# Attention and mixture-of-experts kernel: a new order of work at the border to the first shared phase, and other waits for two DMA streams

**Profile.** One profiled execution on the slowest core, in us unless ns is written; L12 is line 12 of the kernel. 1 busy time (PEld: TensorE's weight loads), 2 busy tenths in 40 slices (PEclk: granted clock), 3 DMA queues, 4 the chain that ended last, 5 costly groups with the idle time before them and its releaser, 6 DMA issues. The chain is left out here.

```text
span 986.6 us, 19001 instructions
## 1 busy us (share of the span) xinstructions
PE 942.4 (96%) x5222; PEld 838.2 (85%) x5223; DVE 518.3 (53%) x1026; ACT 333.0 (34%) x711; POOL 484.7 (49%) x345
## 2 busy tenths in 40 slices
PE   8999998999879989999999999999999999997998
PEld 5767876788779978999999999999999999986887
DVE  5646667988756543333333333333333333366796
ACT  4456553444114322233333333223333332321221
POOL 1136777772266672235545553455555522255660
PEclk9999999999889999999999999999999999998999
DMA  6749985573677757255525545544545422486872
GB/s 210 255 152 402 391 335 190 204 213 109 211 244 256 243 172 256 87 175 172 172 87 173 173 169 171 175 145 168 171 168 171 140 85 85 130 222 200 232 220 83
DMA packets 120645, 187.84 MB, mean 190 GB/s; under 512 B 13600, under 2 KB 71072, under 8 KB 117920
## 3 DMA queue, kind: packets, MB, share of 16 engines
q1 hardware_dynamic: 106704, 107.96, 33.5%
q0 software_dynamic: 13904, 79.44, 23.4%
HBM read 111.85 MB, written 75.50 MB: 190 GB/s over the span
## 5 line engine op out<-in xcount | busy, mean ns | idle before, releaser
L1047 PE MATMUL ps<-whi,xhi 128*128 (+1 forms) x896 | 301.7, 337 | 1.0 <-DVE xlo L1360 0.6
L1049 PE MATMUL ps<-whi,xlo 128*128 (+1 forms) x896 | 291.4, 325 | 0.0
L1048 PE MATMUL ps<-wlo,xhi 128*128 (+1 forms) x896 | 291.3, 325 | 0.0
L1047 PEld LDWEIGHTS ps<-whi,xhi 128*128 128x128 f32 x896 | 171.2, 191 | 1.9 <-issue 1.0
L1048 PEld LDWEIGHTS ps<-wlo,xhi 128*128 128x128 f32 x896 | 171.7, 192 | 0.0
L1049 PEld LDWEIGHTS ps<-whi,xlo 128*128 128x128 f32 x896 | 170.5, 190 | 0.0
L1344 DVE TENSOR_TENSOR hx<-ps,sg 128x352 f32<-128x352 f32 x112 | 58.7, 524 | 197.4 <-ACT sg L783 183.8
L783 ACT ACTIVATE sg<-ps 128x352 f32<-128x352 f32 x112 | 52.0, 465 | 325.9 <-PE ps L1049 290.5
L1366 DVE TENSOR_TENSOR hlo<-ps,hhi 128x384 fp32r<-128x384 f32 x112 | 62.3, 556 | 167.1 <-ACT hhi L826 165.8
L527 POOL CAST whi<-raw 128x2816 fp32r<-128x2816 f32 x16 | 40.6, 2535 | 216.5 <-PE ps L1049 216.5
L1099 PE MATMUL ps<-whi,hhi 128*128 (+1 forms) x333 | 132.2, 397 | 2.3 <-DVE hlo L1366 2.3
(11 more groups left out here) (187 smaller groups left out, 1431.9 us busy)
## 6 DMA issues: line engine op xcount, KB each, us to landing
raw<-wexp_in POOLq DMA_DIRECT2D x18, 2176.0 KB, 9.7
xslot_d<-zero SPq DMA_DIRECT2D x10, 2048.0 KB, 21.7
xg<-xslot_d SPq DMA_DIRECT2D x320, 64.0 KB
yslot_d<-ysb SPq DMA_DIRECT2D x80, 256.0 KB
xg<-xn_d SPq DMA_DIRECT2D x128, 64.0 KB
xq<-x_in SPq DMA_DIRECT2D x16, 256.0 KB, 3.5
gate_d<-gate_out SPq DMA_DIRECT2D x16, 256.0 KB, 2.7
yslot_d<-zero SPq DMA_DIRECT2D x2, 2048.0 KB, 18.4
```

The source lines that it names most:

```text
L1047: pe.matmul(ps[:, 2 + m, 0:INTER], xh, wh, start=(k == 0), stop=False)
L1048: pe.matmul(ps[:, 2 + m, 0:INTER], xh, wl, start=False, stop=False)
L1049: mm = pe.matmul(ps[:, 2 + m, 0:INTER], xl, wh, start=False, stop=(k == KT - 1))
```

**Old kernel.**

| what | value |
|---|---|
| median of 3 runs | 986.23 us (983.38 to 986.71) |
| the profiled execution, its time | 988.22 us |
| its span | 986.6 us |
| PE busy | 942.4 us (96%) |
| DVE busy | 518.3 us (53%) |
| ACT busy | 333.0 us (34%) |
| POOL busy | 484.7 us (49%) |

**Reference program.**

```python
x = x + xattn(layernorm(x), ctx, ctx, ...)           # 4 x 512 tokens of 512 values: retention-like attention, gate, projection
xt = layernorm(x)                                    # input of the feed-forward part
scores = softmax(xt @ Wg.T)                          # 16 experts in 4 groups
# the best 2 groups by their largest score, then the best 4 experts of a token in them
y = sum over its 4 experts of weight * (silu(xt @ W1[e]) * (xt @ W3[e])) @ W2[e]      # inner width 352
z = (silu(xt @ Ws1.T) * (xt @ Ws3.T)) @ Ws2.T        # shared expert, inner width 704, done as two halves of 352
return x + y + z
```

**Change tried.** On DVE the group selection of the second half of the tiles (`r_groups(1)`) goes ahead of the first silu product (`h_mult(0)`), the silu product of tile 1 goes ahead of `r_places`, and the low part of tile 2's input goes into the midst of `r_places`. On PE the first half of tile 1's up product goes ahead of the transposes of tile 0, waiting for silu instead of for the silu product, and its second half ahead of `route`; one more step of the loop is peeled (`ramp=3`). On GpSimd the scatter of tile t waits, for t from 1 on, for the up product of tile t+1 instead of tile t (the last tile's stays), and the gathers of tiles 4 to 7 also wait until the gather before has landed, as those of tiles 1 to 3 did.

```diff
--- before.py
+++ after.py
@@ -578,7 +578,7 @@
             for t in range(NT):
                 if t == XR:
                     pool.wait_ge(rt_slots, 2)
-                pool.wait_ge(mm1, 2 + t + 1)
+                pool.wait_ge(mm1, 2 + (min(t + 2, NT) if t else 1))
                 pool.wait_ge(scat_loaded[t % XR], 16 * (t // XR + 1))
                 if t >= 2:
                     pool.wait_ge(scattered[(t - 2) % XR], 16 * TOPK * ((t - 2) // XR + 1))
@@ -611,8 +611,8 @@
             for p in range(2):
                 hold(pool, y_stored[p], stored)
             for t in range(NT):
-                if 1 <= t < GR:
-                    pool.wait_ge(gathered[t - 1], 16 * TOPK)
+                if 1 <= t < 2 * GR:
+                    pool.wait_ge(gathered[(t - 1) % GR], 16 * TOPK * ((t - 1) // GR + 1))
                 if t >= GR:
                     pool.wait_ge(mm1, 2 + NT + NR + t - 2)
                     pool.wait_ge(comb, TOPK * (t - GR + 1))
@@ -1032,7 +1032,10 @@
                     p = r % 2
                     a, need = which(t, 2 + r)
                     pe.wait_ge(x_lo, base + t + 1)
-                    pe.wait_ge(h_ready, base + t)
+                    if 1 in halves:
+                        pe.wait_ge(h_ready, base + t)
+                    else:
+                        pe.wait_ge(silu, base + t)
                     if base == NT and type(t) is int and t == NR - 1:
                         pe.sem_inc(mm1, 1)
                         return
@@ -1131,13 +1134,13 @@
 
             def up_on(t, r, turn):
                 if type(t) is int and t == 1:
-                    up(0, first, (0,))(t, r, turn)
+                    up(0, first, (1,))(t, r, turn)
                     route()
-                    up(0, first, (1,))(t, r, turn)
                 elif type(t) is not int or t:
                     up(0, first)(t, r, turn)
 
-            pipeline(pe, NT, [(-1, down(0, first)), (0, tr_h(0)), (1, up_on)], ring=XG)
+            up(0, first, (0,))(1, 1, 0)
+            pipeline(pe, NT, [(-1, down(0, first)), (0, tr_h(0)), (1, up_on)], ring=XG, ramp=3)
             pe.wait_ge(rt_done, 1)
             stream(pe, [(NR, True, (down(NT, routed), tr_h(NT), up(NT, routed)), load_words),
                         (NT, True, (down(NT + NR, last), tr_h(NT + NR), up(NT + NR, last)), None)], (-1, 0, 1), XG)
@@ -1426,6 +1429,7 @@
                 step(dve.tensor_tensor(tc, ntile[:, 1, :, None].to_broadcast([P, E, E]),
                                        const[:, None, C_CAP:C_CAP + E].to_broadcast([P, E, E]), ALU.is_gt))
                 step(dve.tensor_reduce(ntile[:, 0, :], tc, AX, ALU.add))
+                x_low(0)(2, 2, 0)
                 step(dve.tensor_reduce(total[:, 0, 0:1], ntile[:, 0, :], AX, ALU.add))
                 step(dve.tensor_scalar(total[:, 1, 0:NL], const[:, C_TILE + NT * TOPK + 1:C_TILE + NT * TOPK + 2 * NL:2], total[:, 0, 0:1], None, ALU.is_ge))
                 step(dve.tensor_reduce(total[:, 0, 1:2], total[:, 1, 0:NL], AX, ALU.add))
@@ -1492,7 +1496,6 @@
                     return
                 if t == 1:
                     r_slots(0, XR)
-                    x_low(0)(2, 2, 0)
                     x_turn(0)(3, 3, 0)
                 if t == 2:
                     r_slots(XR, NT)
@@ -1564,9 +1567,9 @@
             pipeline(dve, NT, [(2, gate_ahead), (1, low_on), (0, stats_late), (0, norm_x1), (-1, norm_x2), (-3, between)], ramp=NT, ring=XR)
 
             r_beaten(1)
+            r_groups(1)
             dve.wait_ge(h_pad, 1)
             h_mult(0)(0, 0, 0)
-            r_groups(1)
             r_indices(1)
             r_experts(1)
             h_low(0)(0, 0, 0)
@@ -1599,7 +1602,7 @@
                         issued["comb"] += 1
                 return fn
 
-            pipeline(dve, NT, [(2, x_turn_on), (1, x_low_on), (0, route_1), (0, h_mult_on), (0, route_2), (-1, add_shared(0)), (0, h_low_on),
+            pipeline(dve, NT, [(2, x_turn_on), (1, x_low_on), (0, h_mult_on), (0, route_1), (0, route_2), (-1, add_shared(0)), (0, h_low_on),
                                (0, second_set), (0, expert_rows)], ramp=11, ring=XG)
             stream(dve, [(NR, True, (x_turn_r, None, x_low_r, None, h_mult(NT), None, None, h_low(NT), None), None),
                          (NT, False, (x_turn(NT + NR), combine(0), x_low(NT + NR), combine(1), h_mult(NT + NR), add_last, combine(2),
```

**Outcome.** Slower: a run takes 0.65% more time than it did.

The changed kernel takes 992.92 us (median of 13 runs, 990.24 to 995.64); the kernel before, run beside it, 987.1 us (13 runs). The ratio is 1.0065, with a 95% interval of 1.0044 to 1.0086. The forecast was 979.2 us with a range of 972 to 987 us. The profiled execution has a span of 995.6 us, against 986.6 us before; it took 997.16 us, more than any of the 13 runs, so the two traces lie 9.0 us apart where the medians lie 5.8 us apart.

What follows compares the result with a forecast made beforehand. The prediction took TensorE, busy 96% of the span, as the bound. From 986.2 us it subtracted 3 (border), 1 (fourth tile) and 3 (last shared phase) to give 979.2 us, range 972 to 987 us.

Steps and rivals of the forecast that it cites:

- the one on the gathers of the last shared phase: Last shared phase: spacing the gathers of tiles 4 to 7 leaves out part of a TensorE stall, 3 us gained.
- stall of 6.87 us: Last shared phase: TensorE's wait after three gathers issued without a pause; 3 us of it counted as gain.
- The strongest way to the other side: Last shared phase: gathers wait some 5.9 us, 10 us new waits against 4 us won, about 992 us; slower 0.14.
- 4 us won at the border: Within the slower case: the gain at the border, set against 10 us of new waits from the gathers.
- The border: Border: filling two TensorE waits and earlier selection remove up to 3.9 us, about 1 us returns; 3 us counted.
- The two waits: Border: TensorE's 1.38 us ahead of tile 0's transposes and 2.53 us for the selection, each filled by half an up product.
- 0.88 us came back at the next down product, where about 1 us had been expected: Next down product: about 1 us returns, as VectorE runs placement and first slots before tile 1's low part.
- they hardly bind for the first three tiles: Later scatter waits: hardly bind for the first three tiles, which GpSimd issues back to back anyway.
- 1 us in the fourth tile: Fourth tile: slots come about 1 us earlier, so TensorE's 5.43 us stall starts and ends earlier; 1 us gained.
- nothing from the routed phase: Routed phase: no gain or loss expected.

**Why the prediction was wrong.**

The forecast was 7 us faster, 979.2 us. The kernel became about 6 us slower, 992.92 us against 987.1 us. The step that failed is the one on the gathers of the last shared phase: it took the new landing waits as pure gain and put their cost at nothing.

**The gathers, the main cause.** The forecast counted 3 us of gain from spacing the gathers of tiles 4 to 7 (the first tile is tile 0), taken from a stall of 6.87 us on TensorE that followed three gathers issued without a pause. The change costs 7.67 us there (136.09 to 143.76 us from the first gather to the end). With the gather waits alone put into the kernel before, it takes 996.52 us against 988.66 us (ratio 1.0084, 1.0055 to 1.0113); with everything but them it takes 985.8 us (0.9965, 0.9941 to 0.9988). The mechanism: a gather has four parts and takes 5.1 to 5.4 us to issue. For tiles 5 to 7 it lands 3.3 to 3.5 us after the last part's instruction has ended (905.31 to 908.78, 914.15 to 917.44, 922.79 to 926.32 us). Chained to the landing of the one before, the gathers start 9.5 us apart on average. VectorE's program adds a gathered tile every 6.3 to 6.7 us where nothing holds it up, and these additions stand ahead of the silu products that TensorE waits for. So VectorE waits 11.2 us for tiles 5 to 7, where it did not wait for a gather before, and TensorE's waits from 865 us on rise from 12.1 to 18.2 us. The remaining 1.6 us of the 7.67 us is not in waits; TensorE's clock was 0.94 of full speed from 865 to 986 us, against 0.96 before. With the chain on all tiles VectorE waits 42.1 us, no stall behind a long run of gathers is left, and the kernel takes 1010.01 us against 988.04 us (ratio 1.0233). On tiles 1 to 3, which were chained before too, VectorE had no such wait. I read this as the lead that the ring of four places gives at the start; no run tests that reading.

The Trainium skill, "Perfetto Trace Analysis", section "DMA Instruction — SWDGE (GPSIMD)", says that the end of such an instruction in the profile is the end of generating its descriptors, not of moving the data. The 3.3 to 3.5 us above agree. The issue rows alone (5.1 to 5.4 us for a tile) make a chained gather look fast enough for a step of 6.3 us.

**The opposite outcome had been named.** The strongest way to the other side was this very mechanism: landing waits of some 5.9 us each, the ring falling behind the additions, 992 us. Being slower was given a chance of 0.14. The numbers to weigh it were in the trace of before: 5 us of issue plus a landing wait of 5.93 us is 11 us for a tile, well over the step of 6.3 us. The landing waits turned out as 3.5 to 5.4 us each, smaller than feared, and enough. That the 992 us came so close is partly luck, since both of its parts were too large: it set 10 us of new waits against 4 us won at the border, and the gather waits alone cost 7.9 us while the rest of the change gave 2.9 us.

**The stall was moved, not removed.** The forecast took the stall of 6.87 us as something that spacing would shorten. It did vanish at its old place, but the chain ends at tile 7, GpSimd was behind by then, and the gathers of tiles 7 to 10 went without a pause (16 instructions from 917.68 to 937.97 us). ScalarE sat 10.96 us behind them and TensorE 5.33 us. The stall was also no fixed part of the kernel: in three kernels that changed only the order or the scatters no wait of TensorE in this phase was longer than 3.32 us, and in two of them the phase took as long as before all the same (136.29 and 136.34 us against 136.09 us).

**The border: waits right, worth wrong.** The forecast counted 3 us there. The two waits did shrink, from 1.38 and 2.53 us to 0.65 and 0.50 us, and 0.88 us came back at the next down product, where about 1 us had been expected. But the new order alone gave nothing that can be measured (987.75 us, ratio 0.9993, 0.9969 to 1.0018), and it added nothing to the later scatter waits (985.8 us with both, 985.86 us with the scatter waits alone). In the trace with the new order alone the fourth tile takes the lead back: the silu of ScalarE is let go 17.13 us after the first scatter in the kernel before and 17.17 us with the new order, and TensorE waited 8.19 us there instead of 5.43 us. The forecast had said that TensorE would come earlier to this stall, but counted the 3 us ahead of it as if they were kept.

**The scatter waits were not idle.** The forecast held that they hardly bind for the first three tiles, and counted 1 us in the fourth tile. They bind at the third: its scatters start after a pause of 1.56 us, the first run is 8 instructions instead of 12, and ScalarE is let go 11.30 us after the first scatter. The stall shrinks from 5.43 to 2.33 us. This part alone gave 985.86 us (0.9977, 0.9955 to 0.9999). That the shorter stall is what gained this is not shown: its trace is 3.4 us shorter than that of before in the last phase, whose code it leaves alone.

**Given back at the start of the routed phase.** The forecast expected nothing from the routed phase. In the trace the changed kernel comes to its start 7.9 us ahead, and 1.0 us is left at 413.62 us. The last two scattered tiles follow each other without a pause, ScalarE stalls behind them, and TensorE waits 2.99 us instead of 1.11 us. An input tile loaded beside the next weights arrives only 2.6 us earlier than before, counted like the lead, and TensorE waits 2.50 us instead of 0.63 us. Its clock was 0.89 and 0.91 of full speed in two stretches, behind each of these waits, that ran at full clock before. The stall behind the scatters shows in each of the three traces with the later scatter waits (2.99 to 3.17 us) and in none of the others (1.11 us). The part of the loads is read from the trace and was not isolated, since the kernel with early scatters had no lead left to show it on.

**What to carry to other kernels.**

Before a wait for a landing is put between transfers that feed a ring, compare rates: issue plus landing of one item against the time in which the consumer uses one up. A ring's lead hides the difference for a few items only; here the chain was new from tile 4 on, and the first wait came at tile 5. Time gained ahead of a stall that another engine's progress ends can lengthen that stall instead of shortening the kernel. The parts of a change that order different engines should be timed apart: here a gain of 0.35% lay under a loss of 0.84%.

**What the runs showed of the hardware.**

Long runs of GpSimd's indirect DMAs went with a standstill of ScalarE that I had not expected to be so regular. With 12 in a row ScalarE's silu was let go 17.13 us (before, scatters), 17.17 us (new order alone) and 17.43 us (before, gathers) after the first of them; with 8 in a row 11.30 us (changed kernel, scatters) and 11.48 us (before, gathers, from 907.46 us); with the 16 in a row of the changed kernel's gathers 22.76 us. That is 1.3 to 2.5 us after the last one's instruction. Runs of 4 are not free of it: in three kernels ScalarE waited 4.70 to 4.81 us behind such a run near 865 us. With the chain on all tiles there were only runs of 4 in the last phase and no such wait.

I read the rows so that what comes late is the signal of the up product. The profile calls it "remote", but in the program this silu waits for the up product's semaphore (`mm1`), and the up product had ended by its rows 6.44 us earlier (before, 274.08 against 280.52 us) or 3.35 us earlier (changed kernel, 272.22 against 275.57 us); other silus start right behind it (before, 267.84 and 267.88 us). GpSimd's next scatter waits for the same value of `mm1`, and it starts 0.24 us behind the silu in both, as the row of before at 280.76 us and that of the changed kernel at 275.81 us show:

```profile
280.76 0.96 POOL L586 DMA_INDIRECT xslot_d<-scat,sloti  x1 [2.32 <-remote]
```

With the scatter waits alone no such wait showed in the fourth tile, though the first run was of 8; there the up product ended at 275.96 us, behind the end of the run (275.19 us). Why the signal comes late is not shown.

TensorE's granted clock was lower behind its long waits. The stretch of twelve us from 928 us, changed kernel and then before:

```profile
928.00:940.00 12.00, 8.19 (x36) 7.45 (x34) 4.62 (x8) 0.98 (x2) 7.64 (x8) 0.78 0.87 254
```
```profile
928.00:940.00 12.00, 12.00 (x72) 11.25 (x71) 11.04 (x18) 2.90 (x6) 7.75 (x8) 1.00 0.77 226
```

The 0.78 is a mean of the two levels, 1.2 and 2.4 GHz. Behind the wait of 6.48 us the matmuls of 128x352 values started 0.29 us apart until 932.08 us and 0.17 us apart from there.
